# Order of TensorE's score matmuls inside an attention slot

**Profile.** How to read it: one execution, slowest core, us unless ns; L and a number is a source line. 1 busy time by engine, 2 the same in 40 slices (tenths; PEclk the granted TensorE clock), 3 DMA queues, 4 the chain that set the end, 5 groups by cost and what they waited for, 6 DMA issues and landing times.

```text
span 986.2 us, 24575 instructions
## 1 busy us (share of the span) xinstructions
PE 882.0 (89%) x9370; PEld 486.1 (49%) x9371; DVE 803.6 (81%) x1225; ACT 681.2 (69%) x1468; POOL 240.0 (24%) x258
## 2 busy tenths in 40 slices
PE   3789599998999999999999999989999999989886
PEld 2563244443444444444444444489999944434342
DVE  7989599999799999999999899954444489998663
ACT  6730387777687787778778787855555577877863
POOL 5660000000577400000000000012222267777100
PEclk9875699999999999999999999999999999999999
DMA  9799740306334130312303031212222141111041
GB/s 180 225 313 296 196 88 4 61 17 173 122 96 114 32 61 4 61 26 38 61 3 60 4 61 26 50 47 67 64 67 64 54 96 43 35 35 43 3 130 43
DMA packets 56353, 77.99 MB, mean 79 GB/s; under 512 B 9857, under 2 KB 34982, under 8 KB 56150
## 3 DMA queue, kind: packets, MB, share of 16 engines
q1 hardware_dynamic: 47608, 54.74, 24.3%
q0 software_dynamic: 8304, 21.64, 6.7%
q10 hardware_dynamic: 346, 0.28, 0.1%
HBM read 44.12 MB, written 32.51 MB: 78 GB/s over the span
## 4 chain that ended last, share of the span: by engine, by line
PE 62%; DVE 16%; ACT 12%; DMA 4%; issue 3%; SPq 2%; POOL 0%; ACTq 0%; DVEq 0%
PE ps L1174 22%; PE ps L1128 13%; ACT work L659 11%; DVE row_max L903 8%; PE ps L1255 7%; PE ps L1264 6%; PE ps L1106 6%; PE ps L1091 3%; DVE xn L745 2%; PE ps L1152 2%; DVE stats L731 1%; DMA max_dram<-max_rows 1%; DMA k_dram<-attn 1%; SPq L450 1%; DVE w_sb L778 1%
## 5 line engine op out<-in xcount | busy, mean ns | idle before, releaser
L903 DVE TENSOR_REDUCE row_max<-ps 128x1 f32<-128x1024 f32 x512 | 606.5, 1219 | 56.5 <-PE ps L1091 28.7
L659 ACT ACTIVATE work<-ps 128x512 f32<-128x512 f32 x1024 | 530.3, 604 | 172.2 <-PE ps L1091 100.7
L1128 PE MATMUL ps<-qf,kf 63*128 63x512 bf16 (+4 forms) x1536 | 329.2, 310 | 49.4 <-ACT work L659 28.8
L1106 PE MATMUL ps<-kf,qf 60*128 60x512 bf16 (+4 forms) x1536 | 356.6, 320 | 12.5 <-DVE row_max L903 10.6
L1174 PE MATMUL ps<-work,vg 128*32 128x512 f32 x2048 | 274.6, 608 | 0.1
L1128 PEld LDWEIGHTS ps<-qf,kf 63*128 63x128 bf16 x1536 | 98.9, 94 | 287.7 <-ACT work L659 190.1
L1091 PE MATMUL ps<-ahead_sb,diag 64*128 64x64 f16 x2560 | 196.6, 191 | 0.0
L1091 PEld LDWEIGHTS ps<-ahead_sb,diag 64*128 64x128 f16 x2560 | 161.0, 96 | 41.7 <-issue 3.1
L577 POOL DMA_DIRECT2D slot_y<-slot_out x71 | 38.3, 540 | 420.1 <-DVE slot_out L1012 419.9
L1106 PEld LDWEIGHTS ps<-kf,qf 60*128 60x128 bf16 x1536 | 106.6, 95 | 51.2 <-DVE row_max L903 34.2
L704 ACT ACTIVATE work<-ps,bias_cols 128x128 f32<-128x128 f32 x284 | 81.1, 368 | 64.4 <-PE ps L1255 64.3
(11 more groups left out here) (148 smaller groups left out, 528.4 us busy)
## 6 DMA issues: line engine op xcount, KB each, us to landing
qf<-q_dram SPq DMA_DIRECT2D x64, 192.0 KB, 5.3
kf<-k_dram SPq DMA_DIRECT2D x32, 192.0 KB, 6.6
slot_x<-picked POOLq DMA_DIRECT2D x1, 4608.0 KB, 14.4
slot_in<-slot_x SPq DMA_DIRECT2D x71, 64.0 KB, 1.8
slot_y<-slot_out POOLq DMA_DIRECT2D x71, 64.0 KB, 1.8
xn<-in_L_attn_x SPq DMA_DIRECT2D x8, 512.0 KB, 6.2
vg<-v_dram SPq DMA_DIRECT2D x16, 236.0 KB, 6.9
v_dram<-work POOLq DMA_DIRECT2D x3, 944.0 KB, 8.4
```

Source lines behind the costliest of these rows:

```text
L659: nc.scalar.activation(probs[:, slot % 2, h], ps[:, t % T_BANKS, :], ACT.Exp).then_inc(exp_done, 1)
L903: reduce(row_max[:, r % 2, h, qt % QT:qt % QT + 1], ps[:, pair(u):pair(u) + 2, :].rearrange("p b q -> p (b q)"), AX.X, ALU.max).then_inc(s ...
L1106: i = mm(bank[:, a - first:z - first], q[:, BEFORE if past else AFTER, :], kf[rows, hg, h // 2, a:z], start=n == 0, stop=n == len(parts_of ...
L1128: i = mm(bank[:, a - first:z - first], keys, qf[rows, hg, h // 2, AFTER if past else BEFORE, a:z], start=n == 0, stop=n == len(parts_of) - ...
```

**Old kernel.**

| what | us |
|---|---|
| median of 3 runs | 990.19 (988.15 to 991.05) |
| time of the profiled execution | 988.07, span 986.2 |
| PE busy, whole span | 882.0 (89%) |
| DVE busy, whole span | 803.6 (81%) |
| ACT busy, whole span | 681.2 (69%) |
| PE's share of the chain that ended last | 62% |
| row maxima, L903 | 512 of 1,219 ns, two in a slot |
| exponentials, L659 | 1,024 of 604 ns, four in a slot |
| PE idle before the transposed scores, L1128 | 49.4, of which 28.8 ended by ACT |
| PE idle before the plain scores, L1106 | 12.5, of which 10.6 ended by DVE |

**Reference program.**

```python
x = L0_attn_x
xn = _layernorm(x, axis=-1)
# attention: B, L, D = 4, 1024, 128; n_heads = 16; head_dim = 8
qkv = (xn @ Wqkv + bqkv).reshape(B, L, 3, n_heads, head_dim)
q, k, v = (qkv[:, :, 0], qkv[:, :, 1], qkv[:, :, 2])
scores = jnp.einsum('bqhd,bkhd->bhqk', q, k) / math.sqrt(head_dim)
bias = -jnp.abs(pos[None, :] - pos[:, None]).astype(jnp.float32)
scores = scores + slopes[None, :, None, None] * bias[None, None]
probs = jax.nn.softmax(scores, axis=-1)
s = jnp.einsum('bhqk,bkhd->bqhd', probs, v).reshape(B, L, D) @ Wout + bout
# g = silu of a layer of top-2 experts on xn
x = x + s * g
```

**Change tried.** In the last step of a slot (n = 3) the matmuls of the plain score are issued ahead of those of the transposed score, and ahead of its wait. The corrections of the two scores of one step are issued in turns, one matmul of the one and one of the other, where the kernel before issues all of the transposed score's first. `spread_maxima` is issued after `weigh_values` of the slot, where the kernel before issues it ahead. The work itself, the banks and the waits of each piece are the same.

```diff
--- before.py
+++ after.py
@@ -22,6 +22,7 @@
 
 
 from contextlib import ExitStack
+from itertools import zip_longest
 
 import numpy as np
 
@@ -1082,16 +1083,24 @@
                 a_piece(*piece)
 
 
-            def own_block(bank, hg, tile, h, half, slope_parts):
+            def own_block(bank, hg, tile, h, half, slope_parts, done):
 
                 at = tile * P - half * HALF
                 rows = slice(64 * (h % 2), 64 * (h % 2) + SUB)
                 for n in range(slope_parts):
                     for c in range(2):
+                        last = n == slope_parts - 1 and c == 1
                         i = mm(bank[:, at + c * SUB:at + (c + 1) * SUB],
                                diag[rows, (hg * GH + h) // 2, n, (1 - c) * SUB:(3 - c) * SUB], ahead_sb[rows, 2 * n + c, :],
-                               start=False, stop=n == slope_parts - 1 and c == 1, skip_group_check=True)
-                return i
+                               start=False, stop=last, skip_group_check=True)
+                        if last and done is not None:
+                            i.then_inc(done, 1)
+                        yield
+
+            def in_turns(*blocks):
+
+                for _ in zip_longest(*blocks):
+                    pass
 
             def scores_main(hg, qt, h, half, u):
 
@@ -1112,9 +1121,7 @@
             def scores_own(hg, qt, h, half, u):
 
                 if qt // QT == half:
-                    i = own_block(ps[:, pair(u) + half, :], hg, qt, h, half, 1)
-                    if half == 1:
-                        i.then_inc(s_ps, 1)
+                    yield from own_block(ps[:, pair(u) + half, :], hg, qt, h, half, 1, s_ps if half == 1 else None)
 
             def scores_t_main(hg, kt, h, half, t):
 
@@ -1133,7 +1140,7 @@
             def scores_t_own(hg, kt, h, half, t):
 
                 if kt // QT == half:
-                    own_block(ps[:, t % T_BANKS, :], hg, kt, h, half, SLOPE_PARTS[hg * GH + h]).then_inc(st_ps, 1)
+                    yield from own_block(ps[:, t % T_BANKS, :], hg, kt, h, half, SLOPE_PARTS[hg * GH + h], st_ps)
 
             def spread_maxima(r):
 
@@ -1209,26 +1216,27 @@
                     for n, h in enumerate(T_ORDER):
                         t, kt = t_at["scores", slot + 1, n], key_tile(j, h)
                         unit, u = units[n // 2], u_at["unit", slot, n // 2]
+                        if n == GH - 1:
+                            scores_main(*unit, n % 2, u)
                         scores_t_main(hg, kt, h, qh, t)
-                        scores_main(*unit, n % 2, u)
-                        scores_t_own(hg, kt, h, qh, t)
-                        scores_own(*unit, n % 2, u)
+                        if n < GH - 1:
+                            scores_main(*unit, n % 2, u)
+                        in_turns(scores_t_own(hg, kt, h, qh, t), scores_own(*unit, n % 2, u))
                 elif filled:
                     for n in (0, 2):
                         fills = [(key_tile(j, T_ORDER[i]), T_ORDER[i], qh, t_at["scores", slot + 1, i]) for i in (n, n + 1)]
                         for fill in fills:
                             scores_t_main(hg, *fill)
-                        for fill in fills:
-                            scores_t_own(hg, *fill)
+                        in_turns(*(scores_t_own(hg, *fill) for fill in fills))
                 elif units:
                     for i, unit in enumerate(units):
                         for half in range(2):
                             scores_main(*unit, half, u_at["unit", slot, i])
-                            scores_own(*unit, half, u_at["unit", slot, i])
+                            in_turns(scores_own(*unit, half, u_at["unit", slot, i]))
+                if slot >= 0:
+                    weigh_values(slot)
                 if round_of(slot, 2) is not None:
                     spread_maxima(round_of(slot, 2))
-                if slot >= 0:
-                    weigh_values(slot)
                 if output_at(slot) is not None:
                     turn_output(output_at(slot))
                 if ranks_at(slot) is not None:
```

**Outcome.** The edit hardly moved the run time (-0.43%).

The kernel after takes 986.83 us (median of 17 executions, 979.85 to 989.0) against 990.19 us; the ratio is 0.9957, with a 95% interval of 0.9942 to 0.9973. It is faster by 3.4 us, a third of the 10 us that were forecast. Taken again beside further executions of the kernel before, the ratio was the same, 0.9957 (0.9936 to 0.9978).

The account below looks back on a forecast made before the run. A TensorE and ScalarE loop of 2.58 us was taken to bound most slots, VectorE's maxima (2.44 us) close behind. Gains of 6, 1 and 8 us, less 5, gave 990 - 10 = 980 us, 8 times in 10 between 971 and 989.

Parts of the forecast that it names:

- The sum of the gains, 15 us: Over the attention's slots: 6 us from plain-score corrections, perhaps 1 from corrections in turns, 8 from the spread.
- The loop: In some 240 of 256 slots, TensorE and ScalarE in turn set the time, 2.58 us from values block to values block.
- TensorE's wait of 0.25 us ahead of the fourth transposed score: Ahead of a slot's last pair: the plain score's 512 columns fit into this idle time but leave the loop little shorter.
- The strongest way to slower: Slots without that wait: lost overlap adds 0.2 us in a third of 240, about 998 us; chance of slower 0.12.
- The plain score's corrections, 0.05 us in half of the slots: Last pair: corrections can run beside the transposed score where the last plain score holds the diagonal, 120 x 0.05 = 6 us.
- Corrections of the two scores issued in turns, 1 us: In the score pairs of a slot: issuing corrections in turns adds perhaps 1 us of gain.
- The spread of the maxima behind the values, 32 x 0.24 = 8 us: Spreading slots take 2.92 us, 0.34 more than others; behind the values only some 0.1 us of that stays.
- The 5 us taken off for VectorE and for waits that move: Taken off the 15 us total, as VectorE's slack shrinks and waits move, leaving 10 us of gain.

Follow-up runs that it names:

- both sets of the kernel after: The unedited kernel after, executed twice over: a median of 986.83 us over 17 executions, then 986.42 us over 12.
- second profile of the kernel after: The kernel after with no edit, profiled in another execution: 986.42 us over 12 executions, the profiled one with a span of 986.5 us.
- first profile after: The kernel after as first profiled, with the whole change against the kernel before: that execution took 980.95 us, span 979.1 us.

**Why the size was wrong and the sign right.**

The forecast was 980 us, 10 us less, and the time fell by 3.4 us to 986.8. It was inside the range, and faster as forecast, but the gain was a third of that forecast. Two things failed. The sum of the gains, 15 us, was too large: its terms, the one for the spread above all, were taken too high for a round and counted in all rounds, and the slots show about 7 us. And there was no term for TensorE's stops and its clock behind them, which take back the rest as far as it is explained.

**Main cause.** A round is 8 slots of the attention's 256. By the starts of its values blocks the change is worth about 0.35 us in a round, 21.49 and 21.62 us before (two kinds in turn) against 21.17 and 21.24 after. The plain score put first gives 0.08 and 0.26 us of it, when it is the only change, and the spread behind the values 0.24 and 0.12; that is the whole. The forecast counted its gain in all 32 rounds, which at 0.35 us would be 11 us, and only some 23 have it: the 18 between the router and the experts (388.23 to 382.75 us, -5.5) and five of the last batch (an estimate, 5 x 0.35 = 1.8 us). That makes about 7 us. In the first five rounds VectorE is busy 97% of the time, with the router's work beside the maxima, and slots 8 to 40 take 89.22 us before and after. With each maximum taken over half of the keys (0.69 in place of 1.22 us of VectorE), in both kernels, the same slots take 87.58 us without and 86.18 with the change: there the gain appears, 0.35 us a round, so VectorE had hidden it. The last rounds, with the projections, don't change either: slots 248 to 254 take 22.54 us before and 22.63 after.

**The rest of the gap, as far as it is explained, lies at TensorE's stops and in the clock behind them.** The executions of both kernels differ in their mean granted clock. Grouped by it, means with the number of executions, over both sets of the kernel after and the 46 of before that ran beside the experiments:

```
mean granted clock     before            after
0.962 and more         989.2 (22)        980.4 (4)
0.958 to 0.961         990.5 (17)        986.0 (9)
under 0.958            993.2 (7)         986.9 (16)
```

In groups of like clock the kernels are 4.5 to 8.8 us apart (the 8.8 rests on four executions), which agrees with the 7 us of the slots. But the upper group holds 22 of 46 executions before and 4 of 29 after. Over all of these executions the means are 990.3 and 985.7 us, 4.6 apart, and the mean clock is 0.9604 and 0.9575; within each kernel 0.001 of the clock goes with about 0.6 us, so the lower clock stands for an estimated 1.8 us. That is a correlation: a long stop adds time itself, beside the clock behind it. In one pair of executions of the kernel after the difference was traced to its place: of 7.4 us between spans of 986.5 and 979.1 us, 4.0 lie where TensorE was idle for a good part of 5 us and then ran at 0.55 of its clock, and 1.9 at a second stop 20 us on, where the clock stayed at 1.00. The Trainium skill, in "TensorE: Matmul & The Clock Gate" ("What's actually happening"), has two levels, 1.2 and 2.4 GHz, for an idle and a busy TensorE; the trace agrees, 0.55 behind the stop and 1.00 away from it. The kernel before has this stop too, with 0.67 of the clock behind it in its profile. Why executions of the kernel after lose clock more often is open. The same is seen with the spread alone behind the values (1 of 12 executions at 0.962 or more) and with the plain score alone first (1 of 12); with the corrections alone in turns, which change no slot, it was 4 of 12, too few to tell from 22 of 46.

Step by step:

- **The loop** that was said to set a slot's time (first transposed score, its exponential on ScalarE, fourth transposed score, values; 2.58 us) was right. After the change the fourth transposed score still starts 0.65 us after ScalarE's first exponential.
- **That TensorE's wait of 0.25 us ahead of the fourth transposed score has room for the plain score** was right, and so was that this by itself wins little. TensorE's wait for ScalarE fell from 28.8 to 8.2 us, its busy time rose by 21 us. The two scores had run beside each other in different row halves; moved into the wait, the plain one takes TensorE's time alone. The strongest way to slower, a plain score that doesn't fit and lengthens the loop, didn't come: with this part alone no ordinary slot is longer, and the kernel took 987.5 us (ratio 0.9972, 0.9957 to 0.9988).
- **The plain score's corrections, 0.05 us in half of the slots,** was mis-sized: with the plain score alone moved, 0.06 to 0.07 us is won in five of 16 slots, not 0.05 in eight. Where the transposed score has corrections too, they have to follow it in its own rows, and they end the pair as before (0.43 us to the values, against 0.32 where only the plain score has some). The forecast overlooked this. It makes 0.17 us a round, 5.4 us over 32, for 6 forecast, and 4 us over the 23 rounds that gain; in the 18 rounds between the router and the experts 2.3 us were measured (388.23 to 385.91).
- **Corrections of the two scores issued in turns, 1 us,** was wrong: alone they left the rounds at 21.49 and 21.62 us (ratio 1.0004, 0.9982 to 1.0026). Corrections of the two scores already ran beside each other in the old order: six of both took 0.28 us, as long as four of one. The Trainium skill, in "TensorE: Matmul & The Clock Gate" ("The mechanism", in the part on packing small matmuls), has matmuls of different row groups overlap; the trace agrees, with starts 0.01 us apart.
- **The spread of the maxima behind the values, 32 x 0.24 = 8 us,** was the term most over-sized, and the step that failed by the most. Per round it is 0.24 and 0.12 us in turn, 0.18 on the average, since the matmul lengthens the next slot by 0.17 us where 0.1 was assumed, and since the slot that spreads took 2.92 us only in every other round and 2.86 in the rest (2.52 and 2.57 after); that makes 5.8 us over 32 rounds and 4 over 23; in the 18 rounds between the router and the experts 2.7 us were measured (388.23 to 385.50). Moved alone it brought 0.6 to 0.9 us in the medians (989.6 against 990.2 and 990.5), with an interval that reaches no change (0.9970 to 1.0003).
- **The 5 us taken off for VectorE and for waits that move** was of the right kind, but it was put in the wrong place. In ordinary rounds VectorE's slack was enough: with maxima over half of the keys they still took 21.18 and 21.23 us. The loss is in the rounds where VectorE had no slack before, and at TensorE's stops and its clock, which the forecast had no term for. That 986.8 us fell inside the forecast's range owes much to these 5 us, which were taken off for another reason, and to that extent it is luck.

**What to carry to other kernels.**

Multiply a gain per step by the steps in which that loop sets the time, not by all of them: a window over each stage shows it (VectorE at 97% in one, 93% in another). An idle gap that is filled with work which ran for nothing beside another matmul is no gain; only what leaves the chain counts, here 0.06 us in the slots where nothing else ended the pair. And a kernel with stops behind which TensorE's clock falls has a spread of several us (979.85 to 989.0 for the kernel after); compare slots in the trace, and many executions, before a gain of half a per cent is believed.

**What the runs showed of the hardware.**

In the last batch VectorE's small operations are held up while GpSimd works through a large one. In the second profile of the kernel after (span 986.5 us), a copy of 128x16 elements to another type, 0.17 us elsewhere, takes 2.18 us, and ends with GpSimd's 2.37 us one:

```profile
877.84 2.37 POOL L603 TENSOR_TENSOR xn<-xn,picked 128x1024 f32<-128x1024 f32 x1
...
878.05 2.18 DVE L913 CAST max_cols<-row_max 128x16 bf16<-128x16 f32 x1
880.15 1.21 DVE L904 TENSOR_REDUCE row_max<-ps 128x1 f32<-128x1024 f32 x1
880.28 2.34 POOL L605 TENSOR_TENSOR xn<-xn 128x1024 f32<-128x1024 f32 x1
881.29 1.37 DVE L917 TENSOR_TENSOR max_cols<-row_max,max_cols 128x16 bf16<-128x16 f32 x1
881.42 0.20 PE L1115 MATMUL ps<-kf,qf 60*128 60x64 bf16 x1 [1.08 <-DVE row_max L904]
...
883.94 0.60 PE L1115 MATMUL ps<-kf,qf 60*128 60x64 bf16 x2 [1.63 <-DVE row_max L904]
...
885.00 1.93 PE L1181 MATMUL ps<-work,vg 128*32 128x512 f32 x8
```

Two such waits in a row delay the maxima, and TensorE stops for 1.08 and then for 1.63 us; the values block behind the stops takes 1.93 us where it takes 1.07 at the full clock. At the second stop of this execution, near 909 us, three more small operations take 1.25, 0.80 and 1.29 us beside GpSimd, TensorE waits 1.06 us for the maxima, and its clock stays at 1.00. The Trainium skill, in "SBUF — State Buffer" ("Who interferes with whom"), has a pair of ports that the two engines share, and that one of them holds for its whole instruction; copies and casts, and operations with both inputs in SBUF, can be caught by it, `tensor_reduce` can't. The trace agrees: the reductions between keep their 1.21 us. Where in GpSimd's instruction the small operation falls differs from one execution to another (1.42 us in the profile before, 0.17 in the first profile after for the same cast), and with it the length of the stop and the clock behind it. That this sets how often an execution loses its clock is a guess, which no run tests.
